# Wide experts computed as three one-pass products of split operands

## What was changed

The products of a wide expert are no longer fp32 matmuls. Tokens, hidden rows and both weights are each split into a high part (the value as fp32r) and a low part (the rest), and each product is the sum of high by high, high by low and low by high. VectorE makes both parts of the first weights, the tokens and the hidden rows, and the low part of the second weights; ScalarE makes the high part of the second weights. The low parts of the weights are written over the weights that were loaded. Gelu of a wide expert writes into a ring of four tiles. For a narrow expert the products stay as they were, and the new semaphores are counted up by drains. ScalarE's loop runs one round less and the last round is written out, without the Gelu of an expert that does not exist.

```diff
+    HIDDEN_RING = 4
+        w1_lo = nc.alloc_sbuf_tensor_at("w1_lo", [P, U, KD, F], fp32r, offset=w1_at)
+        w2_lo = nc.alloc_sbuf_tensor_at("w2_lo", [P, U, JF, D], fp32r, offset=w2_at)
-        h = sb("h", [P, 2, JF, CAP])
-        xt = sb("xt", [P, 2, KD, CAP])
+        xt = sb("xt", [P, 2, KD, P])
+        xt_hi = sb("xt_hi", [P, 2, KD, CAP], fp32r)
+        xt_lo = sb("xt_lo", [P, 2, KD, CAP], fp32r)
+        h = sb("h", [P, 2, JF, P])
+        hid = sb("hid", [P, HIDDEN_RING, CAP])
+        w1_hi = sb("w1_hi", [P, 2, KD, F], fp32r)
+        w2_hi = sb("w2_hi", [P, 2, JF, D], fp32r)
+        h_hi = sb("h_hi", [P, 2, JF, CAP], fp32r)
+        h_lo = sb("h_lo", [P, 2, JF, CAP], fp32r)
...
 # ScalarE, wide expert
+                        if not (is_first(j) and u == 0 and f < HIDDEN_RING):
+                            act.wait_ge(S["hid_lo"], JF // 2 * i + (f - HIDDEN_RING) // 2 + 1)
+                        act.wait_ge(S["hid_ps"], JF * i + f + 1)
+                        nc.scalar.activation(hid[:, f % HIDDEN_RING, :], ps[:, H_BANK + f % H_BANKS, 0:CAP], ACT.Gelu,
+                                             bias=eb1_t[:, f, bias]).then_inc(S["gelu_done"], 1)
+            def w2_hi_parts(j, u, c):
...
+                    act.wait_ge(w2_loaded[u], 16 * (j + 1))
+                    for part in range(2):
+                        fs = slice(part * JF // 2, (part + 1) * JF // 2)
+                        nc.scalar.copy(w2_hi[:, u % 2, fs, :], w2_sb[:, u, fs, :]).then_inc(S["w2_hi"], 1)
...
+            def round_of_gelus(j):
                 c = classes_in(mybir.EngineType.Activation, j)
                 for u in range(U):
-                    gelus(*later(j, u, 1), c[u + 1])
+                    if not (is_last(j, R) and u == U - 1):
+                        gelus(*later(j, u, 1), c[u + 1])
                     biases(j, u, c[u])
+                    if not (is_last(j, R) and u == U - 1):
+                        w2_hi_parts(*later(j, u, 1), c[u + 1])
...
 # VectorE, wide expert: w1_parts, hidden_parts, rows_out, w2_lo_parts
+                        nc.vector.tensor_copy(w1_hi[:, u % 2, :, cols], w1_sb[:, u, :, cols]).then_inc(S["w1_hi"], 1)
+                        dve.wait_ge(S["w1_hi"], 2 * i + part + 1)
+                        nc.vector.tensor_tensor(w1_lo[:, u, :, cols], w1_sb[:, u, :, cols],
+                                                w1_hi[:, u % 2, :, cols].bitcast(fp32),
+                                                ALU.subtract).then_inc(S["w1_lo"], 1)
...
+                    for g in range(JF // 2):
...
+                        nc.vector.tensor_copy(h_hi[:, u % 2, fs, :], ring).then_inc(S["hid_hi"], 1)
+                        dve.wait_ge(S["hid_hi"], JF // 2 * i + g + 1)
+                        nc.vector.tensor_tensor(h_lo[:, u % 2, fs, :], ring, h_hi[:, u % 2, fs, :].bitcast(fp32),
+                                                ALU.subtract).then_inc(S["hid_lo"], 1)
...
                 for u in range(U):
+                    w1_parts(*later(j, u, 2), c[u + 2])
+                    hidden_parts(*later(j, u, 1), c[u + 1])
                     rows_out(*later(j, u, 2), c[u + 2])
                     results_out(j, u, c[u])
+                    w2_lo_parts(*later(j, u, 1), c[u + 1])
...
 # TensorE, wide expert: up, then down
+                            for at, (wp, xp) in enumerate(((w1_hi[:, u % 2], xt_hi), (w1_hi[:, u % 2], xt_lo),
+                                                           (w1_lo[:, u], xt_hi))):
+                                last = nc.tensor.matmul(ps[:, H_BANK + f % H_BANKS, 0:CAP], wp[:, k, half(f)],
+                                                        xp[:, u % 2, k, :], start=(k == 0 and at == 0),
+                                                        stop=(k == KD - 1 and at == 2))
...
+                            for n, (hp, wp) in enumerate(((h_hi, w2_hi[:, u % 2]), (h_hi, w2_lo[:, u]),
+                                                          (h_lo, w2_hi[:, u % 2]))):
+                                last = nc.tensor.matmul(y_bank(at, m), hp[:, u % 2, f, at * P:at * P + m],
+                                                        wp[:, f, :], start=(f == 0 and n == 0),
+                                                        stop=(f == JF - 1 and n == 2))
```

More of the change, by code:

```diff
@@ L87, in gnn_then_hash_routed_experts @@
         eb2_bc = sb("eb2_bc", [P, U, D])
+        w1_at = nc.sbuf_base
         w1_sb = sb("w1_sb", [P, U, KD, F])
+        w1_lo = nc.alloc_sbuf_tensor_at("w1_lo", [P, U, KD, F], fp32r, offset=w1_at)
+        w2_at = nc.sbuf_base
         w2_sb = sb("w2_sb", [P, U, JF, D])
+        w2_lo = nc.alloc_sbuf_tensor_at("w2_lo", [P, U, JF, D], fp32r, offset=w2_at)
         y_bias = sb("y_bias", [P, CB, D])
@@ L176, in gnn_then_hash_routed_experts @@
             slots_made rows_made x1_stored spare_zeroed spare_stored y_bias total_ps count_made class_step classes_made b1_ps b1_sb dve_step pool_step
-            xt_ps xt_sb hid_ps gelu_done down_done y_made y_landed passed""".split()}
+            xt_ps xt_hi xt_sb hid_ps gelu_done hid_hi hid_lo w1_hi w1_lo w2_hi w2_lo down_done y_made y_landed passed""".split()}
         rows_copied = [sem(f"rows_copied{k}") for k in range(K)]
@@ L210, in classes_in, with by_class @@
             return [(word >> (2 * u)) & 3 for u in range(U + AHEAD)]
-        def by_class(eng, c, body):
+        def by_class(eng, c, narrow, wide):
             with eng.If(c < 1):
-                body(P)
+                narrow()
             with eng.Else():
                 with eng.If(c < NONE):
-                    body(CAP)
+                    wide()
         def by_blocks(eng, n, body):
@@ L624, in gelus, with narrow @@
                 bias = bass.ds(expert(j, u), 1)
-                def body(w):
+                def narrow():
                     for f in range(JF):
@@ L631, in body, with wide @@
                         act.wait_ge(S["hid_ps"], JF * i + f + 1)
-                        nc.scalar.activation(h[:, u % 2, f, 0:w], ps[:, H_BANK + f % H_BANKS, 0:w], ACT.Gelu,
+                        nc.scalar.activation(h[:, u % 2, f, :], ps[:, H_BANK + f % H_BANKS, 0:P], ACT.Gelu,
                                              bias=eb1_t[:, f, bias]).then_inc(S["gelu_done"], 1)
-                by_class(act, c, body)
+                def wide():
+                    for f in range(JF):
+                        if not (is_first(j) and u == 0 and f < HIDDEN_RING):
[3 more added lines that the diff above has]
+                                             bias=eb1_t[:, f, bias]).then_inc(S["gelu_done"], 1)
+                with act.If(c < 1):
+                    narrow()
+                with act.Else():
+                    wide()
             def biases(j, u, c):
@@ L646, in body @@
                     last.then_inc(S["y_bias"], 1)
-                by_class(act, c, body)
+                with act.If(c < 1):
+                    body(P)
+                with act.Else():
+                    body(CAP)
+            def w2_hi_parts(j, u, c):
+                i = U * j + u
+                with act.If(c < 1):
+                    for part in range(2):
+                        act.drain().then_inc(S["w2_hi"], 1)
+                with act.Else():
+                    if not (is_first(j) and u == 0):
+                        act.wait_ge(S["down_done"], i)
+                    act.wait_ge(w2_loaded[u], 16 * (j + 1))
+                    for part in range(2):
+                        fs = slice(part * JF // 2, (part + 1) * JF // 2)
+                        nc.scalar.copy(w2_hi[:, u % 2, fs, :], w2_sb[:, u, fs, :]).then_inc(S["w2_hi"], 1)
             c0 = classes_in(mybir.EngineType.Activation, 0)
@@ L651, in _ @@
             gelus(0, 0, c0[0])
-            with act.Fori(0, R) as j:
+            w2_hi_parts(0, 0, c0[0])
+            def round_of_gelus(j):
                 c = classes_in(mybir.EngineType.Activation, j)
                 for u in range(U):
-                    gelus(*later(j, u, 1), c[u + 1])
+                    if not (is_last(j, R) and u == U - 1):
+                        gelus(*later(j, u, 1), c[u + 1])
                     biases(j, u, c[u])
+                    if not (is_last(j, R) and u == U - 1):
+                        w2_hi_parts(*later(j, u, 1), c[u + 1])
+            with act.Fori(0, R - 1) as j:
+                round_of_gelus(j)
+            round_of_gelus(R - 1)
         @block.vector
@@ L898, in _, with w1_parts, narrow, wide @@
             dve.sem_inc(S["classes_made"], 1)
+            def w1_parts(j, u, c):
+                i = U * j + u
+                def narrow():
+                    for part in range(2):
+                        dve.drain().then_inc(S["w1_hi"], 1)
+                        dve.drain().then_inc(S["w1_lo"], 1)
+                def wide():
+                    if not (is_first(j) and u < 2):
+                        dve.wait_ge(S["hid_ps"], JF * (i - 1))
```

(103 more changed lines are left out.)

## The program it belongs to

```python
C = int(np.ceil(T * K_ACTIVE / N_EXPERTS * CAPACITY_FACTOR))      # 320
buf = jnp.zeros((N_EXPERTS, C, D)).at[flat_e, pos_c].add(...)     # rows of each expert
h = jax.nn.gelu(jnp.einsum('ecd,edf->ecf', buf, W1) + b1[:, None, :], approximate=False)
y = jnp.einsum('ecf,efd->ecd', h, W2) + b2[:, None, :]            # D = 256, F = 1024
out = x + mean over the two experts of y[flat_e, pos_c]
```

## Where the time went without the edit

| what | before |
|---|---|
| median of 3 executions | 1310.06 us (1309.33 to 1310.24) |
| profiled execution, its time | 1309.35 us |
| its span | 1307.6 us |
| TensorE matmul busy | 1135.6 us (87%) |
| ScalarE busy | 616.2 us (47%) |
| VectorE busy | 467.2 us (36%) |
| mean granted TensorE clock | 0.952 of full speed |
| TensorE on the chain that ended last | 68% of the span |

### Its profile

The page is one execution under the profiler, slowest core; times in us unless marked ns, Lnnn a source line. Parts: engine busy times, 40 slices in busy tenths (PEclk is TensorE's granted clock), DMA queues, the critical chain, the costliest instruction groups (busy, mean ns, idle before and its releaser), DMA issues.

```text
span 1307.6 us, 23658 instructions
## 1 busy us (share of the span) xinstructions
PE 1135.6 (87%) x6129; PEld 950.6 (73%) x6130; DVE 467.2 (36%) x1383; ACT 616.2 (47%) x1136; POOL 442.7 (34%) x472
## 2 busy tenths in 40 slices
PE   6588887788886826999999999999999999999995
PEld 5477776777776725778787778777777777777774
DVE  2588888878888850111111111011011100101110
ACT  3244444445444423556454655555544544444551
POOL 4256666655666541211211221122111111221121
PEclk9789999889999867999999999999999999999998
DMA  9422232221222013769777987888666675666631
GB/s 319 137 82 81 89 113 83 66 60 56 76 66 70 21 33 100 250 208 274 241 234 213 284 249 211 255 253 251 211 185 210 206 212 173 202 198 205 202 76 14
DMA packets 156789, 211.45 MB, mean 162 GB/s; under 512 B 11800, under 2 KB 137429, under 8 KB 155744
## 3 DMA queue, kind: packets, MB, share of 16 engines
q1 hardware_dynamic: 136800, 191.27, 44.8%
q0 software_dynamic: 19968, 19.94, 8.5%
HBM read 181.99 MB, written 47.26 MB: 175 GB/s over the span
## 4 chain that ended last, share of the span: by engine, by line
PE 68%; DVE 15%; issue 5%; POOL 4%; SPq 3%; ACT 2%; DMA 1%; POOLq 1%; ACTq 0%; DVEq 0%
PE ps L1092 29%; PE ps L1076 27%; DVE rstd L748 6%; PE ps L962 5%; PE ps L951 4%; POOL expert_rows L429 3%; PE ps L1060 2%; DVE rows L753 2%; DVE prod L760 1%; DVE s_lo L704 1%; POOL rstd L437 1%; ACT h L632 1%; SPq L273 1%; DVE picked L810 1%; DVE pos L815 1%
## 5 line engine op out<-in xcount | busy, mean ns | idle before, releaser
L1092 PE MATMUL ps<-w_sb,h 128*128 128x256 f32 (+1 forms) x1728 | 390.9, 382 | 2.8 <-issue 1.7
L1076 PE MATMUL ps<-xt,w_sb 128*128 128x128 f32 (+1 forms) x2048 | 364.8, 334 | 21.4 <-ACT h L632 21.1
L515 POOL DMA_INDIRECT out_dram<-y_out,row_i x104 | 159.1, 1530 | 645.8 <-DVE y_out L925 482.4
L1076 PEld LDWEIGHTS ps<-xt,w_sb 128*128 128x128 f32 x2048 | 293.3, 192 | 92.0 <-ACT h L632 29.1
L1092 PEld LDWEIGHTS ps<-w_sb,h 128*128 128x128 f32 (+1 forms) x1728 | 303.3, 179 | 72.1 <-issue 8.3
L632 ACT ACTIVATE h<-ps,eb_t 128x128 f32<-128x128 f32 (+1 forms) x512 | 198.2, 422 | 92.4 <-PE ps L1076 75.8
L632 ACT ACT_TABLE_LOAD x64 | 82.1, 1283 | 291.1 <-PE ps L1076 285.6
L925 DVE SCALAR_TENSOR_TENSOR y_out<-ps,xr,y_bias 128x256 f32<-128x256 f32 x108 | 48.0, 479 | 340.5 <-PE ps L1092 340.5
L909 DVE COPY xt<-ps 128x256 f32<-128x256 f32 x64 | 36.0, 562 | 363.0 <-PE ps L1060 363.0
L429 POOL DMA_INDIRECT expert_rows<-payload,slot x128 | 131.1, 1025 | 72.6 <-DVE payload L832 37.4
L540 ACT ACTIVATE h_t<-ps,gb_sb 128x256 f32<-128x256 f32 x128 | 54.0, 475 | 139.7 <-PE ps L962 139.7
(11 more groups left out here) (112 smaller groups left out, 1251.0 us busy)
## 6 DMA issues: line engine op xcount, KB each, us to landing
w_sb<-in_L_ffn_W_dram SPq DMA_DIRECT2D x128, 1024.0 KB, 5.8
expert_rows<-spare_rows SPq DMA_DIRECT2D x64, 130.0 KB, 5.3
x_in<-in_x_dram SPq DMA_DIRECT2D x16, 512.0 KB, 3.3
adj_in<-in_adj_dram SPq DMA_DIRECT2D x16, 512.0 KB
eb_bc<-in_L_ffn_b_dram SPq DMA_DIRECT2D x64, 128.0 KB, 5.2
out_dram<-x SPq DMA_DIRECT2D x16, 512.0 KB, 3.4
xr<-expert_rows SPq DMA_DIRECT2D x22, 260.0 KB
xr<-expert_rows SPq DMA_DIRECT2D x42, 130.0 KB
```

The costliest lines, as they stand in the source:

```text
L515: nc.gpsimd.indirect_dma_start(out=out, out_offset=bass.IndirectOffsetOnAxis(ap=row_i[0:m, u, c:c + 1], axis=0), in_=y_out[0:m, u, c, :], ...
L1076: last = nc.tensor.matmul(ps[:, H_BANK + f % H_BANKS, 0:w], w1_sb[:, u, k, half(f)], xt[:, u % 2, k, 0:w], start=(k == 0), stop=(k == KD - 1))
L1092: last = nc.tensor.matmul(y_bank(at, m), h[:, u % 2, f, at * P:at * P + m], w2_sb[:, u, f, :], start=(f == 0), stop=(f == JF - 1))
```

## On the chip

Change in run time: +0.62%.

| what | before | after |
|---|---|---|
| median | 1310.15 us (1309.33 to 1310.56) | 1318.64 us (1315.39 to 1319.81) |
| ratio to before | | 1.0062, 95% interval 1.0043 to 1.0080 |
| profiled execution, its time / span | 1309.35 / 1307.6 us | 1315.39 / 1313.7 us |
| TensorE matmul busy | 1135.6 us (87%) | 1077.4 us (82%) |
| VectorE busy | 467.2 us (36%) | 729.4 us (56%) |

The kernel became 0.6% slower, though TensorE has 58 us less to do. The first two lines are from the page of the kernel before, TensorE's busy tenths in 40 slices and the shares of the chain of waits. The others are from the page of the kernel after: the same two with the clock, the queues and an issue of rows.

What follows compares the result with a forecast made beforehand. The prediction took TensorE to set the pace in the expert stage: 1310 us less 88 us freed on wide experts plus 7 us for delays gave 1229 us, range 1218 to 1248.

Steps and rivals of the forecast that it cites:

- VectorE's new load: Expert stage: splits and results take VectorE 17 us per wide expert, slightly above TensorE's share; a narrow neighbour brings almost nothing.
- what would not hide: Next expert's token copy and Gelus delayed by ScalarE's weight copies: 0.3 us allowed per wide expert, 7 us in all.
- the tightest: Expert stage: the next expert's token copy, behind the hidden splits; covered by the 0.3 us allowed per wide expert.
- The gain on TensorE: Wide experts' products fall to 7.0 and 8.6 us, saving 4.0 us per expert, 88 us over 22.
- 19.65 us: TensorE's time on a wide expert before the change: 8.88 us in its first product, 10.77 us in its second.
- The high part of the hidden rows: VectorE, wide expert: part of the 6.6 us put down for splitting the hidden rows, from 689 and 824 ns rows.
- Narrow experts keep their products: Expert stage, TensorE: products of narrow experts stay as they were; no saving was counted for them.
- The slower case: Hidden splits (6.6 us) stand in series with TensorE on each wide expert: 57 us lost, 1367 us; chance of slower 0.03.

## Looking back

### Why the prediction was wrong

**The main cause.** The change made the loops over the rounds on ScalarE and VectorE longer (295 to 315 and 129 to 357 instructions, counted in the built program), and the longer loops are fetched again in every round. At each of the 15 turns from one round to the next VectorE ran no data instruction for 9.3 to 10.5 us, and at nine of them ScalarE none for 11.2 to 12.8 us; TensorE waited 4.3 to 5.8 us at each, 75 us in all, and lost about 36 us more behind these waits. With the rounds written out on both engines, so that nothing jumps back, the changed kernel took 1207.1 us instead of 1318.6. With the loops kept, but shortened to 239 and 255 instructions by leaving out code that never ran, it took 1210.1. And with 100 instructions that never run (and a branch and a drain that do) put into ScalarE's loop, the kernel before took 1385.5 us in one execution, instead of 1309.9. The chain of waits of the changed kernel shows 4.69 us without an issued instruction right behind the jump back, and the instruction packets (transfers that bring instructions to the engines), 21 before and 171 after, fall to 24 with the short loops.

The Trainium skill, page "Runtime: NRT & Kernel Launch", section "Instruction fetch mechanics", says that a taken branch whose target lies outside the window of instructions that the engine holds at that time stops execution until the target has been fetched. The traces agree with that: 4.69 us without an issued instruction right behind VectorE's jump back, 12.8 us without a data instruction on ScalarE.

**The step that failed.** The prediction reckoned VectorE's new load as the busy time of its data instructions, 17 us for a wide expert and almost nothing for a narrow neighbour, and allowed 7 us in all for what would not hide. The turn of a round was in no term: the jump back, and the fetching of the instructions behind it, were put at nothing without a reason, and they cost 111 us (1318.6 against 1207.1). VectorE was not short of time: with the rounds written out, the same data instructions left TensorE waiting 5.6 + 2.7 + 2.0 = 10.3 us for splits in the whole stage, near the 7 allowed. The time went where no data instruction runs. The wait for the tokens' low part, 6.2 us in the changed kernel, is at the place that the prediction had called the tightest, the next expert's token copy behind the hidden splits; it was not where the time went.

**The gain on TensorE was right.** Foretold were 7.0 and 8.6 us for the two products of a wide expert, from the 0.12 us steps of the graph stage. Measured are 7.0 to 7.3 and 8.7 to 8.8 us, such as in these pieces of the chain of waits in the run without jumps back:

```profile
750.81 7.29 PE ps L1222 x48
765.94 8.76 PE ps L1252 x72
```

Counted from the start of one product to the start of the next, the 22 wide experts took 427 us before and 345 in the run without jumps back: 82 us came free where 88 were forecast. The forecast began from 19.65 us for one, read from rows whose ends overlap the next row (the second product, 10.77 us from 1185.50, ends after 1196.20, where the next begins); from start to start it was 19.4. The high part of the hidden rows was cheaper than reckoned from a row out of PSUM, 0.50 us from SBUF and not 0.82; their low part took the 0.82.

**A gain that was not seen.** "Narrow experts keep their products" was right, but their time fell, and the prediction had put that at nothing. Before, ScalarE loaded a table ahead of each expert's Gelus and again ahead of its biases, 128 loads of 1.283 us in the expert stage, and TensorE waited 0.5 us for Gelu in the middle of each narrow first product. It took 4.49 us, from 1180.38 to the end of its second half. With the change, 2 loads are left in the whole kernel, and the same product takes 3.73 us where nothing else disturbs it. First two rows before, then one after:

```profile
1180.38 1.95 PE L1076 MATMUL ps<-xt,w_sb 128*128 128x128 f32 x16
1182.82 2.05 PE L1076 MATMUL ps<-xt,w_sb 128*128 128x128 f32 x16 [0.49 <-ACT h L632]
...
1188.43 3.73 PE L1210 MATMUL ps<-xt,w_sb 128*128 128x128 f32 x32
```

Over 42 narrow experts that is 32 us. No run undid this alone, so that the loads made the wait is argued, not shown.

**The sum.** 1310 - 82 - 32 + 10 = 1206 us, near the 1207 that the change takes without the jumps. To it come 75 us of waits at the turns and about 36 us more. Most of these are the clock: behind a wait the matmuls of 320 columns start 0.27 us apart where they start 0.15 us apart ahead of it, the levels of 1.2 and 2.4 GHz, and a narrow first product behind a turn takes 5.18 us against 3.73. From the timeline of the changed kernel behind one wait, and its table by stretch there (granted clock 0.50):

```profile
654.96 0.47 PE L1223 MATMUL ps<-xt_lo,w_hi 128*128 128x320 f32 x1
655.22 0.47 PE L1223 MATMUL ps<-xt_hi,w_lo 128*128 128x320 f32 x1
...
654.50:657.60 3.10, 3.08 (x11) 3.08 (x12) 2.55 (x4) 1.75 (x4) 0.00 (x0) 0.50 0.28 44
```

The mean granted clock from 620 to 1200 us is 0.95, and 1.00 without the waits; 5% of 580 us is 29 us, an estimate. So about 1318 us. That this lies so near to the 1310 of before is chance: 103 us gained and 111 us lost have nothing to do with each other.

**The other side.** The slower case was named as the hidden splits standing in series with TensorE on each wide expert, 1367 us. That did not happen: with the rounds written out, TensorE waited 10.3 us for splits in the whole stage. So the kernel did become slower, but not for the reason that was named.

### What to carry to other kernels

Count the instructions in the body of each engine's loop, both arms of every branch included, when a change adds cases to it: code that never runs can cost as much as code that does. When a chain of waits shows "issue" right behind a loop's line and the instruction packets grow with the rounds, shorten the loop or write the rounds out; here either gave back over 105 us. And write out every loop that stands, not one: written out on ScalarE alone, the change still took 1318.9 us, on VectorE alone 1277.3.

### What the runs showed of the hardware

- On ScalarE and VectorE, loops of 129, 239, 255 and 295 instructions (from places 388, 150, 420 and 157 of their engine's program) were held over the rounds; those of 315, 357 and 399 (from 167, 444 and 157) were fetched again in each. The bound between 295 and 315 may also hang on where in the program a loop lies (ScalarE's moved from place 157 to 167); that was not tried. Instructions that follow the loop did no harm (100 of them, 1309.9 us).
- One reading that fits, an estimate: VectorE's second stand at the turn, 2.35 us, came at a jump from place 455 of its program to 466, and 64 packets brought the 8091 written-out instructions of two engines, some 128 each. If pieces of 128 begin at one such place between 456 and 466, on ScalarE too, and every 128 places from there, the four loops that were held touch at most three pieces and the three others four. Then the place would count as well as the length.
- TensorE's own loop grew from 521 to 833 instructions with the change and was not in the way: with the two other loops written out, TensorE stood at no turn.
- The stand at a turn was 9.3 to 10.5 us on VectorE and 11.2 to 12.8 us on ScalarE, and it hides behind other work only so far: VectorE stood 9.6 us at one turn, and TensorE lost 5.8 of it.
- Straight code cost nothing visible here: 3200 instructions on ScalarE and 4891 on VectorE, 74 packets, ran without a wait at a turn.
- After a wait of 5.8 us TensorE went on at the lower level of its granted clock (0.50 from 654.5 to 657.6 us, 1.00 ahead of the wait). With such waits at 15 turns the stalls cost about half as much again as their own length (111 us for 75).
